# Sparse attention's head loop: the next head's low weights made in two pieces in two steps, its high weights cast ahead of the maxima

## The chip, the cores and the metric

One core of a Trainium2 chip. The metric is the device time of one execution in microseconds (us), given as a median over several runs. Engines are named as in the profile: PE is TensorE, ACT is ScalarE, DVE is VectorE, POOL is GpSimd, SP is SyncE (here it only issues transfers).

## What is computed

The program runs two layers of a hybrid network on 1024 tokens of width 256: sparse attention, feed-forward, dense attention, feed-forward, then linear attention, feed-forward, dense attention, feed-forward. The change is in the first, sparse attention, with 16 heads of 128 channels. Cut to what matters here:

```
q  = rope(rmsnorm(x @ Wq + bq))            # per head; lk likewise from Wlk, lv = x @ Wlv + blv
sc = where(causal, q @ ck.T / sqrt(D), NEG) # ck, cv: every 4 tokens pressed into one entry
tv, ti = top_k(sc, 8)                       # softmax over the 8 best entries, applied to cv
local  = softmax over a window of 128 tokens, q @ lk.T, applied to lv
out    = x + (mean of both, all heads) @ Wo + bo
```

So each head needs a projection of all tokens by a 256x384 matrix (q, lk and lv side by side), and every tile of tokens then goes through normalisation, rotation, scores, top 8, two softmaxes and the product with the values.

## The kernel before

The token axis has T = 8 tiles of 128 rows. The function `heads` runs one software pipeline over 16 heads x 8 tiles. A *step* n handles the projection of tile n and, in the same step, later stages of earlier tiles: the rotation of tile n-1, the transposes of tile n-2, scores and maxima of tile n-3, exponentials, sums and scaling of tile n-4, transposed probabilities of tile n-5, the product with the values of tile n-6. 16 steps make a pair of heads. Pair 0 is written out, pairs 1 to 6 are a hardware loop, pair 7 is written out, and a short tail of 7 steps drains the pipeline. Within a step each engine has a fixed order, written by hand, and engines wait for each other by semaphores.

The order of VectorE in a step: copy of the projection from PSUM with the bias added (L604); four rotations of tile n-1, two for each of q and lk (L613, L615); the choice of the picked entries of tile n-4 with their sum (L626), and the reciprocals of the sums (L630, L632); the maxima of tile n-3 (L639, L640, L643, L645). L604, L639, L640 and L645 read PSUM; L613, L615 and L626 read two tensors in SBUF.

The order of GpSimd in a step: one addition that completes the rotation of tile n-1 (L683), then the sum of squares of tile n plus a constant (L688) and its power -1/2 (L690). The rotation of tile n on VectorE, in the next step, waits for this power; the transposes on TensorE wait for L683.

The projection is made exact enough by splitting its weights into a high part `wp[0]`, rounded to fp32r, and a low part `wp[1]`, the rest. The trace calls the raw weights `a_w`, the parts `a_wh` and `a_wl`. One split serves one head and is prepared in the fifth step of the head before (n = 4 prepares head 1 of the pair, n = 12 head 0 of the next pair). VectorE casts the whole 128 x 768 tensor (K = 2 halves of 384 columns) at the very end of its step (`split_high`, L597). GpSimd waits for it at the end of its own step and subtracts, again the whole tensor in one instruction (`split_low`, L675):

```
                    if splits(n, pair, first, last):
                        split_high(*splits(n, pair, first, last))
```

The semaphore `split_ready` counts one for each split. TensorE waits for it at the first tile of each head (L514), and SyncE before it loads the next weights into the buffer (L498). SyncE also waits for the last tile of the head whose buffer it overwrites, by `qkv_ready` (L499). The first head's split is made by VectorE alone, ahead of the loop, in the function that compresses the entries.

Of the kernel before, what the change touches and what calls it, by code (L numbers as in the profile page):

```python
# [7 lines left out]
ALU = mybir.AluOpType  # L8
ACT = mybir.ActivationFunctionType
AX = mybir.AxisListType  # L10
F32 = mybir.dt.float32
# [7 lines left out]
T = S // P  # L19
K = D // P  # L20
# [251 lines left out]
def compress(nc, sem, d, a):  # L272
# [12 lines left out]
    with ExitStack() as ctx:  # L285
# [3 lines left out]
        w, mx, total = sb("w", [P, S]), sb("mx", [P, C]), sb("total", [P, C])  # L289
# [89 lines left out]
        @block.vector  # L379
        def _(dve):  # L380
            dve.wait_ge(wcmp_in, 32)
            nc.vector.tensor_copy(wcmp_wide[:], wcmp[:].rearrange("p (k o) -> p k o", o=1).to_broadcast([P, K, P])).then_inc(wide_ready, 1)

            dve.wait_ge(w_in[0], 32)
            nc.vector.tensor_copy(wp[0][:, 0], w_heads[:, 0]).then_inc(high_ready, 1)
            dve.wait_ge(high_ready, 1)
            nc.vector.tensor_tensor(wp[1][:, 0], w_heads[:, 0], wp[0][:, 0].bitcast(F32), ALU.subtract).then_inc(split_ready, 1)
            dve.wait_ge(logits_ready, 1)
            w4 = w[:].rearrange(by_four, r=RATIO)
            nc.vector.tensor_reduce(mx[:], w4, AX.X, ALU.max).then_inc(max_ready, 1)  # L390
            dve.wait_ge(max_ready, 1)
            over = [P, C, RATIO]
            nc.vector.tensor_tensor(w4, w4, mx[:].rearrange("p (c o) -> p c o", o=1).to_broadcast(over),
                                    ALU.subtract).then_inc(shifted, 1)
            dve.wait_ge(exp_ready, 1)
            nc.vector.tensor_reduce(total[:], w4, AX.X, ALU.add).then_inc(chain, 1)
            dve.wait_ge(chain, 1)
            nc.vector.reciprocal(total[:], total[:]).then_inc(chain, 1)
            dve.wait_ge(chain, 2)
            nc.vector.tensor_tensor(w4, w4, total[:].rearrange("p (c o) -> p c o", o=1).to_broadcast(over),  # L400
                                    ALU.mult).then_inc(weights_ready, 1)
            dve.wait_ge(weights_ready, 1)
            for k in range(K):
                nc.vector.tensor_tensor(prod[:, k, :], xnT[:, k, :], w[:], ALU.mult).then_inc(chain, 1)
            dve.wait_ge(chain, 4)
            nc.vector.tensor_reduce(entT[:], prod[:].rearrange("p k (c r) -> p k c r", r=RATIO), AX.X,
                                    ALU.add).then_inc(entries_ready, 1)
            dve.wait_ge(kv_done, 1)
            dve.wait_ge(wkv_in, 32)
            for c in range(CT):  # L410
                nc.vector.tensor_tensor(ckv[:, c, :], ps[:, 2 + c, 0:2 * DA], bkv[:], ALU.add).then_inc(kv_ready, 1)
            dve.wait_ge(rstd_ready, 1)
            dve.wait_ge(tables_ready, 1)
            for c in range(CT):
                nc.vector.scalar_tensor_tensor(rope[:, c, :], ckv[:, c, 0:DA], rs[:, c:c + 1], straight_c[:, c, :],
                                               ALU.mult, ALU.mult)
                last = nc.vector.scalar_tensor_tensor(
                    cross[:, c, :].rearrange("p (b c) -> p b c", b=2),
                    ckv[:, c, 0:ROT_A].rearrange("p (b c) -> p b c", b=2)[:, ::-1, :], rs[:, c:c + 1],
                    crossed_c[:, c, :].rearrange("p (b c) -> p b c", b=2), ALU.mult, ALU.mult)  # L420
            last.then_inc(rope_ready, 1)


def heads(nc, sem, d, a):
# [17 lines left out]
    with ExitStack() as ctx:  # L442
# [34 lines left out]
        def splits(n, pair, first, last):  # L477

            if n == SPLIT and not last:
                return 1, pair  # L480
            if n == T + SPLIT and not last and (not isinstance(pair, int) or pair < PAIRS - 1):
                return 0, pair + 1
            return None

        def live(n, first, last):

            return (n >= 0 or not first) and not (last and n >= 0)
# [5 lines left out]
        @block.sync  # L493
        def _(sp):

            with sp.Fori(1, PAIRS) as pair:
                for s in range(2):
                    sp.wait_ge(split_ready, 2 * pair - 1 + s)  # L498
                    sp.wait_ge(qkv_ready, PAIR * pair - PAIR + T * (s + 1))  # L499
                    h = pair * 2 + s  # L500
                    sp.dma_start(w[:, s], d["wqkv"][bass.ds(h, 1)].rearrange("o (k p) n -> (o p) k n", p=P)).then_inc(w_in[s], 16)
                    sp.dma_start(bias[:, s], d["bqkv"][bass.ds(h, 1), :].to_broadcast([P, 3 * DA])).then_inc(w_in[s], 16)

        @block.tensor
        def _(pe):
            pe.wait_ge(mask_in, 16)

            def pair_of_heads(pair, first=False, last=False):
                for n in steps(first, last):
                    i = pair * PAIR + n  # L510
                    if live(n, first, last):

                        if n % T == 0:
                            pe.wait_ge(split_ready, pair * 2 + n // T + 1)  # L514
                        if n >= 2 or not first:
                            pe.wait_ge(qkv_ready, i - 1)
                        passes = [(xs, ws, k) for xs, ws in products(xp, wp) for k in range(K)]
                        for e, (xs, ws, k) in enumerate(passes):
                            mm = nc.tensor.matmul(ps[:, PROJ + n % 2, 0:3 * DA], xs[:, k, n % T * P:(n % T + 1) * P],  # L519
                                                  ws[:, n // T, k, :], start=(e == 0), stop=(e == len(passes) - 1))  # L520
                        mm.then_inc(proj_done, 1)
# [69 lines left out]
        def _(dve):  # L591
            dve.wait_ge(tables_ready, 1)

            def split_high(s, pair):

                dve.wait_ge(w_in[s], pair * 32 + 32)
                nc.vector.tensor_copy(wp[0][:, s], w[:, s]).then_inc(high_ready, 1)  # L597

            def pair_of_heads(pair, first=False, last=False):
                for n in steps(first, last):  # L600
# [20 lines left out]
                    if live(m, first, last):  # L621

                        t = m % T
                        wide = end_col(t) - SPARSE
                        dve.wait_ge(exp_ready, i - 3)
                        nc.vector.scalar_tensor_tensor(probs[:, m % 2, SPARSE:SPARSE + wide], marked[:, m % 2, 0:wide],  # L626
                                                       PICKED / 2, expo[:, m % 2, 0:wide], ALU.is_ge, ALU.mult,
                                                       accum_out=sums[:, m % 2, 1:2]).then_inc(picked, 1)
                        dve.wait_ge(picked, i - 3)
                        nc.vector.tensor_scalar(sums[:, m % 2, :], sums[:, m % 2, :], 1e-9, 2.0, ALU.max, ALU.mult).then_inc(sums_ready, 1)  # L630
                        dve.wait_ge(sums_ready, i - 3)
                        nc.vector.reciprocal(recip[:, m % 2, :], sums[:, m % 2, :]).then_inc(recip_ready, 1)  # L632
                    m = n - 3
                    if live(m, first, last):

# [8 lines left out]
                                                ALU.mult, ALU.min)  # L644
                        nc.vector.match_replace(marked[:, m % 2, 0:hi - SPARSE], tops[:, m % 2, :], ps[:, bank, SPARSE:hi],  # L645
                                                PICKED).then_inc(stats_ready, 1)
                    if splits(n, pair, first, last):
                        split_high(*splits(n, pair, first, last))

            pair_of_heads(0, first=True)  # L650
            with dve.Fori(1, PAIRS - 1) as pair:
# [17 lines left out]

        @block.gpsimd  # L670
        def _(pool):
            def split_low(s, pair):

                pool.wait_ge(high_ready, pair * 2 + s + 1)
                nc.gpsimd.tensor_tensor(wp[1][:, s], w[:, s], wp[0][:, s].bitcast(F32), ALU.subtract).then_inc(split_ready, 1)  # L675

            def pair_of_heads(pair, first=False, last=False):
                for n in steps(first, last):
                    i = pair * PAIR + n
                    m = n - 1  # L680
                    if live(m, first, last):
                        pool.wait_ge(rope_ready, i)
                        nc.gpsimd.tensor_tensor(turn[:, m % 2, :, 0:ROT_A], turn[:, m % 2, :, 0:ROT_A], cross[:, m % 2],  # L683
                                                ALU.add).then_inc(turn_ready, 1)
                    if live(n, first, last):

                        pool.wait_ge(squares_ready, i + 1)
                        nc.gpsimd.tensor_tensor(ms[:, n % 2, :], ssq[:, n % 2, :], eps[:], ALU.add).then_inc(ms_ready, 1)  # L688
                        pool.wait_ge(ms_ready, i + 1)
                        nc.gpsimd.tensor_tensor(rs[:, n % 2, :], ms[:, n % 2, :], half_power[:], ALU.pow).then_inc(rstd_ready, 1)  # L690
                    if splits(n, pair, first, last):
                        split_low(*splits(n, pair, first, last))

            pair_of_heads(0, first=True)
            with pool.Fori(1, PAIRS - 1) as pair:
# [1716 lines left out]
```

## Time and profile before

| | |
|---|---|
| median of 3 runs | 1556.89 us (1555.49 to 1557.96) |
| profiled execution | 1555.36 us, span 1553.8 us, mean granted clock 0.926 |
| PE | busy 1350.4 us, 87% of the span |
| DVE | 987.2 us, 64% |
| ACT | 884.2 us, 57% |
| POOL | 488.4 us, 31% |
| the head loop | from about 60 to 520 us |

The shares are averages over stages with different limits; only the head loop is touched by the change. The span is the time between the first and the last instruction of the profiled execution; 1.56 us of its time lie around it. A busy PE is not PE at its peak: ends of matmuls are modelled, and neighbours overlap a little. A timeline row has its start, its duration, engine, line and tensors; brackets hold the time that the engine sat idle before it, and what it waited for.

### The profile page before, as it was taken

The page shows a single profiled execution, that of the slowest core. Times are in us where ns is not written, and L with a number is a line of the kernel's source. Part 1 is how long each engine was busy: PE and PEld are TensorE (multiplying, and loading weights), DVE is VectorE, ACT ScalarE, POOL GpSimd, SP SyncE. Part 2 cuts the span into 40 slices and gives each one's busy share as a digit, 9 for nine tenths or more (in the row PEclk, how much of TensorE's full clock was granted, in tenths as well). Part 3 has the DMA queues.
Part 4 walks back from the last instruction along what each step waited for, and adds up shares of the span by engine and source line. Part 5 has one row for each costly group of instructions (what it writes and reads, how often), then busy time and mean ns, then how long its engine had stood idle before and what let it go on. Part 6 is the DMA issues. An engine that isn't in the chain of part 4 may idle for free. (4 is left out here: it accounts for less than half of the span.)

```text
span 1553.8 us, 27460 instructions
## 1 busy us (share of the span) xinstructions
PE 1350.4 (87%) x9166; PEld 1004.6 (65%) x9166; DVE 987.2 (64%) x3022; ACT 884.2 (57%) x2570; POOL 488.4 (31%) x856
## 2 busy tenths in 40 slices
PE   2599999999999895896789999798799898899889
PEld 1488888889889783695444444486455675445467
DVE  4699999999999514435468996323257345777241
ACT  2288888888888601421457778441675423557631
POOL 3244444444444122344330000344012341123343
PEclk9799999999999997997969999998899798789899
DMA  4010010010000002100000000001100100000000
GB/s 172 4 32 16 16 30 15 15 30 15 15 31 2 1 0 86 69 0 7 1 1 2 2 2 2 1 1 40 58 1 2 41 1 7 2 2 3 2 1 28
DMA packets 20355, 29.51 MB, mean 19 GB/s; under 512 B 3984, under 2 KB 17056, under 8 KB 19872
## 3 DMA queue, kind: packets, MB, share of 16 engines
q1 hardware_dynamic: 20256, 28.23, 5.6%
q8 instruction: 58, 0.95, 0.3%
q14 instruction: 41, 0.34, 0.1%
HBM read 26.91 MB, written 1.05 MB: 18 GB/s over the span
## 5 line engine op out<-in xcount | busy, mean ns | idle before, releaser
L2108 ACT ACTIVATE arena<-ps 128x512 f32<-128x512 f32 (+3 forms) x384 | 184.4, 582 | 57.6 <-PE ps L1842 57.3
L1961 DVE TENSOR_REDUCE btlow<-ps 128x1 f32<-128x512 f32 x256 | 159.4, 684 | 43.8 <-PE ps L1833 43.7
L753 ACT ACTIVATE h_probs<-h_probs,h_recip 128x256 f32<-128x256 f32 (+1 forms) x256 | 107.8, 468 | 36.8 <-DVE h_recip L632 33.0
L683 POOL TENSOR_TENSOR xn<-xn,h_cross 128x128 f32<-128x128 f32 x128 | 65.5, 511 | 196.9 <-DVE h_cross L615 196.9
L613 DVE SCALAR_TENSOR_TENSOR xn<-h_qkv,h_rs,arena 128x128 f32<-128x128 f32 x256 | 107.9, 422 | 2.3 <-POOL h_rs L690 2.3
L690 POOL TENSOR_TENSOR h_rs<-h_ms,a_power 128x2 f32<-128x2 f32 x128 | 90.7, 709 | 10.0
L538 PE MATMUL ps<-ident,h_probs 128*128 128x128 f32 x432 | 72.4, 283 | 19.1 <-ACT h_probs L753 18.2
L1833 PE MATMUL ps<-btst 48*128 48x512 f32 x256 | 82.2, 465 | 3.0 <-ACT btst L2071 0.8
L519 PE MATMUL ps<-a_wh,xl 128*128 128x384 f32 x256 | 83.4, 407 | 0.9 <-PEq L285 0.9
L744 ACT ACTIVATE xn<-h_qkv 128x128 f32<-128x128 f32 x256 | 78.7, 324 | 4.6 <-DVE h_qkv L604 4.6
L727 ACT ACTIVATE h_probs<-ps,h_negmax 128x256 f32<-128x256 f32 (+1 forms) x128 | 58.9, 460 | 34.1 <-DVE xn L645 33.4
L939 PE MATMUL ps<-xh,f_gul 128*128 128x512 f32 x224 | 72.5, 406 | 5.7 <-PEq L2134 2.4
L228 ACT ACTIVATE xh<-ps 128x256 fp32r<-128x256 f32 x40 | 15.4, 384 | 108.5 <-PE ps L219 108.3
L1958 DVE CUSTOM_DVE_ANT_0 ctmasked<-ps,c_future 128x128 f32<-128x128 f32 (+3 forms) x128 | 56.9, 487 | 30.0 <-PE ps L1833 29.9
L550 PE MATMUL ps<-h_probsT,h_qkv 128*128 128x128 f32 x480 | 74.6, 275 | 0.5 <-ACT h_ctxT L720 0.5
L1911 PE MATMUL ps<-arena,bv 128*17 128x256 f32 x1024 | 72.4, 397 | 2.7 <-ACT arena L2108 2.7
L565 PE MATMUL ps<-h_qkT 128*128 128x128 f32 x480 | 74.2, 274 | 0.0
L604 DVE TENSOR_TENSOR h_qkv<-ps,a_bias 128x384 f32<-128x384 f32 x128 | 70.3, 549 | 5.8 <-PE ps L519 5.8
L565 PEld LDWEIGHTS ps<-h_qkT 128*128 128x128 f32 x480 | 71.1, 191 | 3.2
L939 PE MATMUL ps<-xl,f_guh 128*128 128x512 f32 x224 | 71.6, 402 | 0.0
L939 PE MATMUL ps<-xh,f_guh 128*128 128x512 f32 x224 | 71.6, 402 | 0.0
L615 DVE SCALAR_TENSOR_TENSOR h_cross<-h_qkv,h_rs,a_crossed 128x64 f32<-128x64 f32 x256 | 71.2, 278 | 0.0
(412 smaller groups left out, 3642.3 us busy)
## 6 DMA issues: line engine op xcount, KB each, us to landing
a_w<-in_wqkv SPq DMA_DIRECT2D x16, 384.0 KB, 3.1
a_bias<-in_bqkv SPq DMA_DIRECT2D x16, 192.0 KB, 3.3
a_wo<-in_wo SPq DMA_DIRECT2D x1, 2048.0 KB, 11.8
f_raw<-in_w_gu SPq DMA_DIRECT2D x4, 512.0 KB, 9.9
i_gu<-in_wq_gu SPq DMA_DIRECT2D x1, 1408.0 KB, 6.1
arena<-in_b_win SPq DMA_DIRECT2D x1, 1280.0 KB, 6.5
x<-in_x SPq DMA_DIRECT2D x1, 1024.0 KB, 5.3
a_mask<-in_mask_a SPq DMA_DIRECT2D x1, 1024.0 KB, 8.7
```

The source lines that it names most:

```text
L519: mm = nc.tensor.matmul(ps[:, PROJ + n % 2, 0:3 * DA], xs[:, k, n % T * P:(n % T + 1) * P], ws[:, n // T, k, :], start=(e == 0), stop=(e = ...
L538: mm = nc.tensor.transpose(ps[:, PFLIP + m % 2, b * P:(b + 1) * P], probs[:, m % 2, b * P:(b + 1) * P], ident[:])
L550: mm = nc.tensor.matmul(ps[:, CTX, 0:P], value, probsT[:, m % 2, b * P:(b + 1) * P], start=(b == blocks(t)[0]), stop=(b == blocks(t)[-1]))
L565: nc.tensor.matmul(ps[:, bank, b * P:(b + 1) * P], q, qkT[:, (m - 1 + b) % KV_RING, 1, :], start=False, stop=False)
L613: nc.vector.scalar_tensor_tensor(turn[:, m % 2, j, :], row, r, straight[:, j, m % T, :], ALU.mult, ALU.mult)
L690: nc.gpsimd.tensor_tensor(rs[:, n % 2, :], ms[:, n % 2, :], half_power[:], ALU.pow).then_inc(rstd_ready, 1)
L744: ins = nc.scalar.activation(sq[:, n % 2, j, :], qkv[:, n % V_RING, j * DA:(j + 1) * DA], ACT.Square, accum_out=ssq[:, n % 2, j:j + 1])
L753: ins = nc.scalar.activation(probs[:, m % 2, c0:c1], probs[:, m % 2, c0:c1], ACT.Copy, scale=recip[:, m % 2, j:j + 1])
L939: last = nc.tensor.matmul(ps[:, bank + i % 2, :], ws[:, k, columns], xs[:, k, n * BANK:(n + 1) * BANK], start=(e == 0), stop=(e == len(pas ...
L1833: nc.tensor.matmul(ps[:, bank, 0:wide], st[rows(h, ROWS), h // 2, 0, t * P:(t + 1) * P], st[rows(h, ROWS), h // 2, 1, c * BANK:c * BANK + ...
L1961: nc.vector.tensor_reduce(tops[:, h, t, c:c + 1], scores, AX.X, ALU.max).then_inc(piece_read, 1)
L2108: nc.scalar.activation(probs[b % PROBS][:, e, c0:BANK], ps[:, bank_of("st", i), c0:BANK], ACT.Exp, scale=float(DH) ** -0.5).then_inc(exp_r ...
```

## The change

Three edits go together. First, `split_high` moves from the end of VectorE's step to the place between the reciprocal of the sums (L632) and the maxima (L639). Second, GpSimd's subtraction is cut at the middle into two pieces of 384 columns: piece 0 stands where the whole one stood, piece 1 at the same place one step later, at n = 5 and n = 13. Third, `split_ready` now counts pieces, so the waits ask for K times as many, and the first split, which stays whole, adds K at once.

```
-            nc.vector.tensor_tensor(wp[1][:, 0], w_heads[:, 0], wp[0][:, 0].bitcast(F32), ALU.subtract).then_inc(split_ready, 1)
+            nc.vector.tensor_tensor(wp[1][:, 0], w_heads[:, 0], wp[0][:, 0].bitcast(F32), ALU.subtract).then_inc(split_ready, K)
...
+        def late_splits(n, pair, first, last):
+
+            return splits(n - 1, pair, first, last) if n else None
+
...
-                    sp.wait_ge(split_ready, 2 * pair - 1 + s)
+                    sp.wait_ge(split_ready, (2 * pair - 1 + s) * K)
...
-                            pe.wait_ge(split_ready, pair * 2 + n // T + 1)
+                            pe.wait_ge(split_ready, (pair * 2 + n // T + 1) * K)
...
                         nc.vector.reciprocal(recip[:, m % 2, :], sums[:, m % 2, :]).then_inc(recip_ready, 1)
+                    if splits(n, pair, first, last):
+                        split_high(*splits(n, pair, first, last))
                     m = n - 3
...
-                    if splits(n, pair, first, last):
-                        split_high(*splits(n, pair, first, last))
...
-            def split_low(s, pair):
+            def split_low(k, s, pair):
 
                 pool.wait_ge(high_ready, pair * 2 + s + 1)
-                nc.gpsimd.tensor_tensor(wp[1][:, s], w[:, s], wp[0][:, s].bitcast(F32), ALU.subtract).then_inc(split_ready, 1)
+                nc.gpsimd.tensor_tensor(wp[1][:, s, k], w[:, s, k], wp[0][:, s, k].bitcast(F32), ALU.subtract).then_inc(split_ready, 1)
...
-                        split_low(*splits(n, pair, first, last))
+                        split_low(0, *splits(n, pair, first, last))
+                    if late_splits(n, pair, first, last):
+                        split_low(1, *late_splits(n, pair, first, last))
```

Line numbers behind the added function grow by 4, those of the maxima by 6. How the order moves, first on VectorE at the end of step n = 4, from the choice of the picked entries to the qkv copy of the next step; before:

```order
L626 SCALAR_TENSOR_TENSOR h_probs,h_sums<-xn,h_expo 128x128
L630 TENSOR_SCALAR h_sums<-h_sums 128x2
L632 RECIPROCAL h_recip<-h_sums 128x2
L639 TENSOR_REDUCE h_negmax<-ps 128x1
L640 MAX h_tops<-ps 128x8
L643 TENSOR_SCALAR h_negmax<-h_tops 128x1
L645 MATCH_REPLACE xn<-h_tops,ps 128x128
L597 CAST a_wh<-a_w 128x768
L604 TENSOR_TENSOR h_qkv<-ps,a_bias 128x384
```

and with the change:

```order
L630 SCALAR_TENSOR_TENSOR h_probs,h_sums<-xn,h_expo 128x128
L634 TENSOR_SCALAR h_sums<-h_sums 128x2
L636 RECIPROCAL h_recip<-h_sums 128x2
L601 CAST a_wh<-a_w 128x768
L645 TENSOR_REDUCE h_negmax<-ps 128x1
L646 MAX h_tops<-ps 128x8
L649 TENSOR_SCALAR h_negmax<-h_tops 128x1
L651 MATCH_REPLACE xn<-h_tops,ps 128x128
L608 TENSOR_TENSOR h_qkv<-ps,a_bias 128x384
```

The cast has moved in front of the four instructions of the maxima; nothing else on VectorE has.

On GpSimd, in the steps n = 4 and n = 5 of the hardware loop (the ISA row is the wait for the cast, REGISTER_ALU works out the count of a wait); before:

```order
L683 TENSOR_TENSOR xn<-xn,h_cross 128x2x64
L687 REGISTER_ALU
L688 TENSOR_TENSOR h_ms<-h_ssq,a_eps 128x2
L690 TENSOR_TENSOR h_rs<-h_ms,a_power 128x2
L674 ISA
L675 TENSOR_TENSOR a_wl<-a_w,a_wh 128x768
L683 TENSOR_TENSOR xn<-xn,h_cross 128x2x64
L687 REGISTER_ALU
L688 TENSOR_TENSOR h_ms<-h_ssq,a_eps 128x2
L690 TENSOR_TENSOR h_rs<-h_ms,a_power 128x2
```

and with the change:

```order
L687 TENSOR_TENSOR xn<-xn,h_cross 128x2x64
L691 REGISTER_ALU
L692 TENSOR_TENSOR h_ms<-h_ssq,a_eps 128x2
L694 TENSOR_TENSOR h_rs<-h_ms,a_power 128x2
L678 ISA
L679 TENSOR_TENSOR a_wl<-a_w,a_wh 128x384
L687 TENSOR_TENSOR xn<-xn,h_cross 128x2x64
L691 REGISTER_ALU
L692 TENSOR_TENSOR h_ms<-h_ssq,a_eps 128x2
L694 TENSOR_TENSOR h_rs<-h_ms,a_power 128x2
L679 TENSOR_TENSOR a_wl<-a_w,a_wh 128x384
```

The subtraction of 768 columns has become two of 384, with the additions and powers of step n = 5 between them.

## Rows read from the trace of the kernel before

**Rows 1.** Busy time by stretch: the head loop, and a feed-forward stretch of dense matmuls.

```profile
core 0: us, PE busy (x) PEld busy (x) DVE busy (x) ACT busy (x) POOL busy (x), PEclk, DMA share, GB/s
60.00:520.00 460.00, 432.62 (x3096) 400.76 (x3096) 434.66 (x1774) 388.37 (x1502) 207.08 (x397) 1.00 0.06 18
640.00:680.00 40.00, 40.00 (x188) 33.41 (x186) 16.20 (x18) 20.80 (x33) 18.55 (x16) 1.00 0.07 29
```

**Rows 2.** Timeline of DVE in steps n = 4, 5, 6 of a head with a split.

```profile
447.29 0.55 DVE L604 TENSOR_TENSOR h_qkv<-ps,a_bias 128x384 f32<-128x384 f32 x1
...
449.93 0.42 DVE L639 TENSOR_REDUCE h_negmax<-ps 128x1 f32<-128x256 f32 x1 [0.43 <-PE ps L567]
...
450.94 0.55 DVE L597 CAST a_wh<-a_w 128x768 fp32r<-128x768 f32 x1
451.40 0.55 DVE L604 TENSOR_TENSOR h_qkv<-ps,a_bias 128x384 f32<-128x384 f32 x1
451.87 1.67 DVE L613 SCALAR_TENSOR_TENSOR xn<-h_qkv,h_rs,arena 128x128 f32<-128x128 f32 x1
...
454.12 0.27 DVE L626 SCALAR_TENSOR_TENSOR h_probs<-xn,h_expo 128x128 f32<-128x128 f32 x1
...
455.84 0.55 DVE L604 TENSOR_TENSOR h_qkv<-ps,a_bias 128x384 f32<-128x384 f32 x1
...
458.97 0.55 DVE L604 TENSOR_TENSOR h_qkv<-ps,a_bias 128x384 f32<-128x384 f32 x1
```

**Rows 3.** Timeline of POOL in the same steps.

```profile
451.56 1.82 POOL L675 TENSOR_TENSOR a_wl<-a_w,a_wh 128x768 fp32r<-128x768 f32 x1 [0.93 <-DVE a_wh L597]
454.27 0.45 POOL L683 TENSOR_TENSOR xn<-xn,h_cross 128x128 f32<-128x128 f32 x1 [0.88 <-DVE h_cross L615]
```

**Rows 4.** Timeline of PE in the same steps: the transposes of the rotated tile.

```profile
454.78 0.44 PE L529 MATMUL ps<-ident,xn 128*128 128x128 f32 x2 [0.61 <-POOL xn L683]
```

**Rows 5.** The line L675 over the whole execution (ns: least, median, most).

```profile
L675 POOL TENSOR_TENSOR a_wl<-a_w,a_wh x15: 1816/1821/1841, 71.4 to 480.8; 128x768 fp32r<-128x768 f32 x15
```

**Rows 6.** Timeline of DVE, steps n = 11 to 15 of pair 7, without a split.

```profile
503.93 0.42 DVE L626 SCALAR_TENSOR_TENSOR h_probs<-xn,h_expo 128x256 f32<-128x256 f32 x1
...
505.66 0.55 DVE L604 TENSOR_TENSOR h_qkv<-ps,a_bias 128x384 f32<-128x384 f32 x1
...
507.72 0.17 DVE L632 RECIPROCAL h_recip<-h_sums 128x2 f32<-128x2 f32 x1
508.31 0.42 DVE L639 TENSOR_REDUCE h_negmax<-ps 128x1 f32<-128x256 f32 x1 [0.42 <-PE ps L567]
...
509.37 0.56 DVE L604 TENSOR_TENSOR h_qkv<-ps,a_bias 128x384 f32<-128x384 f32 x1
509.84 0.34 DVE L613 SCALAR_TENSOR_TENSOR xn<-h_qkv,h_rs,arena 128x128 f32<-128x128 f32 x1
...
512.57 0.56 DVE L604 TENSOR_TENSOR h_qkv<-ps,a_bias 128x384 f32<-128x384 f32 x1
513.05 0.34 DVE L613 SCALAR_TENSOR_TENSOR xn<-h_qkv,h_rs,arena 128x128 f32<-128x128 f32 x1
...
515.71 0.55 DVE L604 TENSOR_TENSOR h_qkv<-ps,a_bias 128x384 f32<-128x384 f32 x1
```

**Rows 7.** Timeline of POOL in the same steps.

```profile
504.09 0.58 POOL L683 TENSOR_TENSOR xn<-xn,h_cross 128x128 f32<-128x128 f32 x1 [1.82 <-DVE h_cross L615]
...
508.02 0.20 POOL L688 TENSOR_TENSOR h_ms<-h_ssq,a_eps 128x2 f32<-128x2 f32 x1 [0.36 <-ACT xn L744]
508.30 0.71 POOL L690 TENSOR_TENSOR h_rs<-h_ms,a_power 128x2 f32<-128x2 f32 x1
...
511.73 0.71 POOL L690 TENSOR_TENSOR h_rs<-h_ms,a_power 128x2 f32<-128x2 f32 x1
```

**Rows 8.** Transfers by line: size of one, median us from issue to landing.

```profile
a_w<-in_wqkv SPq DMA_DIRECT2D x16, 384.0 KB, 3.1
```

**Rows 9.** Groups by form: another subtraction on POOL, of 512 columns; busy us, mean ns.

```profile
L1020 POOL TENSOR_TENSOR f2hl<-f2h,f2hh 128x512 fp32r<-128x512 f32 x16 | 20.6, 1291 | 25.7 <-ACT f2hh L977 25.7
```

## The prediction, made before the changed kernel was run

> **What bounds the kernel now.** I read the windows first. From 60 to 520 us, where the head loop runs, TensorE is busy 432.62 of 460 us and VectorE 434.66, at a granted clock of 1.00 [rows 1]: two engines are nearly full, so it matters which of them waits for the other, and where. Then I read VectorE's timeline over the steps that the change touches. I call a step from one qkv copy (L604) to the next, and A, B and C the steps n = 4, 5, 6 of a head (n = 12, 13, 14 for the second head of a pair). In [rows 2] A runs from 447.29 to 451.40 (4.11 us), B to 455.84 (4.44), C to 458.97 (3.13). In A, VectorE waits 0.43 us for the scores before the maxima (L639), and only after the maxima casts the high halves (L597, 0.55 us). In B its first rotation (L613) takes 1.67 us. The reader should lay this beside GpSimd's row [rows 3]: the subtraction for the low halves (L675) runs from 451.56 for 1.82 us, to 453.38, and L613 ends at 453.54, 0.16 after it. L604, which started at 451.40, overlapped the same subtraction and kept its 0.55. L604 reads PSUM and one SBUF tensor, L613 two SBUF tensors. TensorE shows the delay later: it waits 0.61 us for the rotated tile [rows 4].
>
> The pattern occurs 15 times, always near 1.82 us [rows 5]: two heads in pairs 0 to 6, one in pair 7. The second head of pair 7 prepares nothing, so its steps show what A, B and C take without any split [rows 6]: A from 505.66 to 509.37, 3.71 us, B to 512.57, 3.20, C to 515.71, 3.14; L613 takes 0.34 there, so the stall in B is 1.33. The 0.42 us wait for the scores is still there. The split therefore costs 0.40 us in A, 1.24 in B and nothing in C: **1.64 us per head, 24.6 us for 15**. That is the most the change can return.
>
> **The change, part by part.** I carry the times of [rows 6, 7] forward, since there nothing else disturbs the three steps.
>
> *The cast ahead of the maxima.* L632 ends at 507.89, the scores come at 508.31. VectorE is empty between. The cast was issued at 450.94 and L604 followed at 451.40 [rows 2], so it takes 0.46 us of VectorE's issue time; placed at about 507.81 it ends at 508.36 and the maxima can be issued at 508.27, before the scores are there. The cover is that wait for TensorE; without it the cast would cost the 0.40 us again. Behind the moved cast stand the maxima, and behind these ScalarE's exponentials; none starts later. The cast's own wait for its load is also moved ahead of the maxima; that load (3.1 us to land, [rows 8]) is issued once the previous user of its buffer is finished, four steps of over 3 us before, so it waits for nothing. Gain in A: 0.40.
>
> *What the cast does to GpSimd.* Until now it ran while GpSimd was idle; now GpSimd's L688 (508.02, 0.20 us) falls inside it [rows 7]. No row shows a cast beside a GpSimd operation. The bounds are no hold-up, and a hold-up to the cast's end. The nearest row: L683 takes 0.58 us where it follows VectorE's L626 of 0.42, and 0.45 where L626 takes 0.27 [rows 2, 3, 6, 7]; its end moves with L626's. So GpSimd is held by VectorE too, and I take the hold-up: L688 ends about 0.20 after the cast, 508.56 instead of 508.22, and L690 ends at 509.35 instead of 509.01.
> The Trainium skill ("SBUF — State Buffer", section "Who interferes with whom") counts a cast among the operations that can take the port pair shared with GpSimd, and says that the one that issues first keeps it for its whole length; this speaks against where the cast now stands. By it the sum is the one below; without the hold-up it is the first rival's.
>
> *The two pieces.* A piece is 128x384. GpSimd's 128x512 subtraction to the same type takes 1.29 us and the 128x768 one 1.82 [rows 5, 9]; a straight line through both gives 1.02 us for 384 (two of them 2.05, so 0.23 more work on an engine that is busy 207 of 460 us). The bounds are half of 1.82, 0.91, and the 512 row itself, 1.29. Piece 0 starts 0.07 after L690, the spacing of such rows, so it runs from 509.42 to 510.44, beside maxima and L604, which read PSUM. Only its tail meets L613: that ends 0.16 after the piece, 510.60, where it would have ended at 510.18. **Stall in B 0.42** (0 to 0.69 by the bounds). Piece 1 comes in B behind L683, L688 and L690, which ends at 512.44 [rows 7]: it runs from 512.51 to 513.53, L613 of C ends at 513.69 instead of 513.39. **Stall in C 0.30** (0.19 to 0.57). The stall in B does not enlarge it, as all of GpSimd's chain in B follows VectorE's L615 and moves with it. Next in GpSimd's queue is L683 of the next step, which waits for L615 anyway. SyncE's wait on the later count is one step later than before, but the load behind it also waits for the end of the head, three steps further on; TensorE needs the second count at the next head, two steps on. Both cost nothing.
>
> *The first split.* Pair 0's first head: in the pipeline's start no such hole stands before the maxima, so I count no gain in A there.
>
> *Sum.* Per split 0.40 + 1.24 - 0.42 - 0.30 = 0.92 us; 14 of them 12.9, the first 0.5: **13.4 us**. VectorE is the engine that paces B and C then, and TensorE keeps up: in [rows 6] it runs the same three steps at 10.05 us where I forecast 10.8. The profiled execution took 1555.36 us, 1553.8 of it span; 13.4 less is 1542.0. It lies 1.5 under the median of the runs, 1556.89; from that median I get **1543.5 us**.
>
> **The rivals.**
> *GpSimd is not held by the cast.* L690 stays at 509.01, piece 0 ends at 510.10, L613 at 510.26: stall 0.08 in B. Per split 1.26, in all 18.5: 1538.4 us. For it: the cast reads one tensor; against: it moves twice the columns of L604 in the same 0.55 us [rows 2], and so asks more of the memory than L626, which did hold GpSimd.
> *The hole closes.* If scores come sooner once TensorE no longer stalls, the cast pays its 0.40 in A: 0.52 per split, 7.8 in all, 1549.1 us. Against it: the hole is 0.42 in the head without a split as well [rows 6]; it is the length of a chain that starts at VectorE's own reciprocal.
> *The stall only moves.* If a piece loses the race against L613, it waits for VectorE's four rotations and L626, about 1.2 us, and then stands in front of L683 and L690, on which L613 of the next step waits: some 0.7 per piece, 0.24 left per split, about 3 us in all: 1553.5, no change. Piece 0 is due 0.42 and piece 1 0.54 ahead of L613's issue, which speaks against it.
> The same section of the Trainium skill says that issue order alone decides who blocks, so by it this is a matter of those margins.
> *Slower: the clock.* The place is the head loop itself, which now runs at 1.00. Should the denser work bring TensorE to its lower level (1.2 instead of 2.4 GHz), each microsecond there loses half of its work: 27 us at the low level eat the 13.4, 33 make the kernel slower by 0.2% (1560.0), and 40 would give 1563.5 us. Against it: from 640 to 680 us TensorE was busy 40.00 of 40 us at 1.00 [rows 1].
>
> **How the numbers follow.** Forecast 0.65, no hold-up 0.20, hole closed 0.08, stall moved 0.04, clock 0.03. A measurement of this kernel can tell about 0.2%, 3.1 us, from no change. The first three are faster by more: 0.93. The fourth is the same, 0.04; the clock is slower, 0.03. The unknown prices alone, all low (0.91 us pieces, no hold-up: 0 and 0.19), give 21.4 us, 1535.5; all high (0.69 and 0.57) 5.3, 1551.6. Both ends at once are unlikely, so the range takes the first rival and the second and a little beyond: 1537 to 1550.
>
> **What would show it.** In the profile after: the 15 casts ahead of L639's successor, and the wait before it gone; first rotations of about 0.76 us in B and 0.64 in C; 30 subtractions of 1.02; L688 in A stretched to some 0.5 us; A, B, C near 3.7, 3.6, 3.4. Wrong would be: L688 of A at 0.20 (first rival), A near 4.1 (second), C with a rotation that waits for L690 (third), a clock under 1.00 between 60 and 510 us (fourth).

## The result

The changed kernel takes 1536.66 us (median of 4 runs, 1529.63 to 1539.35) where the kernel before takes 1557.01 (median of 4): 20.35 us less. The recorded ratio of the runs is 0.9871 with a 95% interval of 0.9849 to 0.9892; the two medians alone give 0.9869. The forecast was 1543.5 in a range from 1537 to 1550. The direction was right; the gain was half as large again as the 13.4 us forecast, and the time lies 0.3 us outside the range. The four runs scatter by far more than 0.3, but the loop's own length, which follows, misses the forecast clearly.

All of the gain is in the head loop. From the start of the first qkv copy to that of the last it took 457.53 us before (58.18 to 515.71) and takes 436.57 now. These are the first and the last such copy in VectorE's timeline after the change, with line numbers grown by 4 (L608 was L604):

```profile
59.17 0.56 DVE L608 TENSOR_TENSOR h_qkv<-ps,a_bias 128x384 f32<-128x384 f32 x1 [4.51 <-PE ps L523]
...
495.74 0.55 DVE L608 TENSOR_TENSOR h_qkv<-ps,a_bias 128x384 f32<-128x384 f32 x1
```

That is 20.96 us. The profiled execution itself is only 16.0 us shorter (1539.35 against 1555.36): the loop began 1.0 us later, and behind it 1041.9 us are left to the span's end, against 1038.1 before, over stages in which the change touches nothing. Over the nine profiled executions of this case that rest lies anywhere between 1035.5 and 1042.1 us, so the loop's own length is the better gauge below.

The windows of the loop after the change, the answer to [rows 1]:

```profile
core 0: us, PE busy (x) PEld busy (x) DVE busy (x) ACT busy (x) POOL busy (x), PEclk, DMA share, GB/s
60.00:500.00 440.00, 428.69 (x3100) 402.22 (x3099) 419.55 (x1774) 389.59 (x1506) 212.22 (x413) 1.00 0.06 19
```

TensorE is now busy 97% of the stretch, up from 94%, and its clock is still 1.00.

VectorE's timeline over the steps A, B and C of a head, the answer to [rows 2] (here L617 was L613, L601 was L597, L636 was L632, L645 was L639):

```profile
402.39 0.55 DVE L608 TENSOR_TENSOR h_qkv<-ps,a_bias 128x384 f32<-128x384 f32 x1
...
404.44 0.17 DVE L636 RECIPROCAL h_recip<-h_sums 128x2 f32<-128x2 f32 x1
404.56 0.56 DVE L601 CAST a_wh<-a_w 128x768 fp32r<-128x768 f32 x1
405.05 0.42 DVE L645 TENSOR_REDUCE h_negmax<-ps 128x1 f32<-128x256 f32 x1
...
406.11 0.56 DVE L608 TENSOR_TENSOR h_qkv<-ps,a_bias 128x384 f32<-128x384 f32 x1
406.58 0.50 DVE L617 SCALAR_TENSOR_TENSOR xn<-h_qkv,h_rs,arena 128x128 f32<-128x128 f32 x1
...
409.39 0.55 DVE L608 TENSOR_TENSOR h_qkv<-ps,a_bias 128x384 f32<-128x384 f32 x1
409.86 0.47 DVE L617 SCALAR_TENSOR_TENSOR xn<-h_qkv,h_rs,arena 128x128 f32<-128x128 f32 x1
...
412.65 0.55 DVE L608 TENSOR_TENSOR h_qkv<-ps,a_bias 128x384 f32<-128x384 f32 x1
```

A takes 3.72 us, B 3.28, C 3.26. The wait of 0.43 us ahead of the maxima is gone, the cast lies in its place. The first rotation of B takes 0.50 us instead of 1.67, that of C 0.47 instead of 0.34.

GpSimd's timeline beside it, the answer to [rows 3, 7] (L692 was L688, L694 was L690, L679 was L675), and its line of subtractions over the whole execution, the answer to [rows 5]:

```profile
404.76 0.41 POOL L692 TENSOR_TENSOR h_ms<-h_ssq,a_eps 128x2 f32<-128x2 f32 x1 [0.38 <-ACT xn L750]
405.25 0.71 POOL L694 TENSOR_TENSOR h_rs<-h_ms,a_power 128x2 f32<-128x2 f32 x1
405.93 1.00 POOL L679 TENSOR_TENSOR a_wl<-a_w,a_wh 128x384 fp32r<-128x384 f32 x1
...
408.23 0.19 POOL L692 TENSOR_TENSOR h_ms<-h_ssq,a_eps 128x2 f32<-128x2 f32 x1
408.50 0.71 POOL L694 TENSOR_TENSOR h_rs<-h_ms,a_power 128x2 f32<-128x2 f32 x1
409.18 1.00 POOL L679 TENSOR_TENSOR a_wl<-a_w,a_wh 128x384 fp32r<-128x384 f32 x1
```

```profile
L679 POOL TENSOR_TENSOR a_wl<-a_w,a_wh x30: 997/1002/1009, 71.9 to 464.7; 128x384 fp32r<-128x384 f32 x30
```

Three things are to be seen. L692 of A takes 0.41 us instead of 0.20, and ends at 405.17, 0.05 after the cast. A piece starts 0.03 us *before* the recorded end of the power ahead of it (405.96, 409.21), while the power starts 0.08 after the L692 that it waits for. And a first rotation ends 0.15 us after its piece (407.08 after 406.93, 410.33 after 410.18).

### The profile page after: what moved, and what is told of

It reads as the page before. It is cut to its first block and busy times, and to the rows that moved or that the text cites. A ratio compares the mean times of both kernels' runs of the same rounds, so it can differ in the third digit from the quotient of the medians.

```text
span 1537.6 us, 27483 instructions
## 1 busy us (share of the span) xinstructions
PE 1352.3 (88%) x9166; PEld 1009.2 (66%) x9166; DVE 971.4 (63%) x3022; ACT 886.0 (58%) x2570; POOL 492.7 (32%) x871
## 5 line engine op out<-in xcount | busy, mean ns | idle before, releaser
L694 POOL TENSOR_TENSOR h_rs<-h_ms,a_power 128x2 f32<-128x2 f32 x128 | 90.9, 710 | 10.0
L617 DVE SCALAR_TENSOR_TENSOR xn<-h_qkv,h_rs,arena 128x128 f32<-128x128 f32 x256 | 92.6, 362 | 2.3 <-POOL h_rs L694 2.3
L523 PE MATMUL ps<-a_wh,xl 128*128 128x384 f32 x256 | 83.2, 406 | 0.9 <-PEq L285 0.9
L608 DVE TENSOR_TENSOR h_qkv<-ps,a_bias 128x384 f32<-128x384 f32 x128 | 70.4, 550 | 5.8 <-PE ps L523 5.8
```

Of the source, the lines that this page charges most:

```text
L617: nc.vector.scalar_tensor_tensor(turn[:, m % 2, j, :], row, r, straight[:, j, m % T, :], ALU.mult, ALU.mult)
```

## The experiments

From these rows I formed a theory for the sizes: the cast holds GpSimd only to the cast's own end; a subtraction follows the power at once, since it waits for nothing of it; a rotation that meets a subtraction ends 0.15 us after it; a step otherwise takes what it took without a split. Seven runs were made. Where a ratio is given, it is the recorded one of 4 executions against 7 of the kernel before on the same chip, with its 95% interval. Lengths of A, B and C are those of one head of the hardware loop.

**The change again**, without an edit.

> The changed kernel once more, in five rounds, to size the gain. Theory: the gain is made in the head loop, some 1.43 us for each split (A 3.71, B 3.28, C 3.25 us), 20 to 21 us in all, so the ratio is near 0.987 again and the loop is shorter by 21 us in this trace too. Rival: part of the 20 us came from stages behind the loop, whose clock differs from run to run; then the ratio falls back towards 0.991, the 13.4 us of the prediction.

Ratio 0.9867 (0.9841 to 0.9893), median 1536.22 us. The loop took 436.63 us in this trace, 0.06 from the first one; A, B and C were 3.70, 3.30 and 3.26. So the gain is the loop's, and it repeats.

**The cast alone**: the kernel before with

```
                         nc.vector.reciprocal(recip[:, m % 2, :], sums[:, m % 2, :]).then_inc(recip_ready, 1)
+                    if splits(n, pair, first, last):
+                        split_high(*splits(n, pair, first, last))
                     m = n - 3
...
-                    if splits(n, pair, first, last):
-                        split_high(*splits(n, pair, first, last))
```

> Only the cast moves; the subtraction stays whole. Theory (the subtraction starts as soon as the power ahead of it ends, the cast holds L688 only to its own end, the rotation ends 0.15 us after the subtraction): A 3.71, the whole subtraction ends some 0.98 us after the rotation would have, B about 4.10, C 3.13; gain 0.74 us for each split, 10 to 11 us. Rival (the prediction's own terms, subtraction 0.07 after the power and the power 0.34 late): the rotation 1.22 late, B 4.4, gain 0.44 for each split, 6 us.

Ratio 0.9920 (0.9902 to 0.9938), loop 446.67 us, 10.86 less than before; A 3.71, B 4.11, C 3.13. In its timeline the whole subtraction and the rotation beside it are:

```profile
412.95 1.81 POOL L675 TENSOR_TENSOR a_wl<-a_w,a_wh 128x768 fp32r<-128x768 f32 x1
...
413.59 1.32 DVE L613 SCALAR_TENSOR_TENSOR xn<-h_qkv,h_rs,arena 128x128 f32<-128x128 f32 x1
```

The rotation is 0.98 us longer than its 0.34 and ends at 414.91, 0.15 after the subtraction. The rival, which kept the prediction's terms, asked for 1.22 and 6 us. Even with the whole subtraction, the earlier place returns half of the gain: 0.41 in A, where the cast fills the wait, and 0.33 in B, as the subtraction starts that much sooner against the rotation.

**The pieces alone**: the change with the two cast lines put back behind the maxima.

```
-                    if splits(n, pair, first, last):
-                        split_high(*splits(n, pair, first, last))
                     m = n - 3
...
                                                 PICKED).then_inc(stats_ready, 1)
+                    if splits(n, pair, first, last):
+                        split_high(*splits(n, pair, first, last))
```

> Only the subtraction is cut in two; the cast stays behind the maxima. Theory: A 4.11 as before; piece 0 starts 0.07 after the cast and ends 0.35 after the rotation would have, so the first rotation of B is 0.50 late, B about 3.62; piece 1 as in the change, C 3.25; gain 0.70 us for each split, 10 to 11 us. With the cast alone at 10 to 11 the two halves then add up to the change. Rival: the halves are no sum, because the cast's place frees the time in which piece 0 hides; then the pieces alone give under 5 us.

Ratio 0.9928 (0.9907 to 0.9949), loop 447.41 us, 10.12 less than before; A 4.12, B 3.63, C 3.26. Piece 0 and the rotation:

```profile
414.46 1.00 POOL L679 TENSOR_TENSOR a_wl<-a_w,a_wh 128x384 fp32r<-128x384 f32 x1 [0.94 <-DVE a_wh L601]
414.77 0.85 DVE L617 SCALAR_TENSOR_TENSOR xn<-h_qkv,h_rs,arena 128x128 f32<-128x128 f32 x1
```

The two halves add up: 10.86 and 10.12 are 20.98, the change gives 20.96. The rival, that they depend on each other, fell. The stalls in B show why: the rotation is 1.33 us too long before, 0.98 with the cast moved, 0.51 with the pieces, 0.16 with both. Each half takes its own share off, as long as some of the stall is left.

**Three pieces**: the change with the 768 columns cut into three, for n = 4, 5, 6 and 12, 13, 14; all counts of `split_ready` become three a split.

```
-                nc.gpsimd.tensor_tensor(wp[1][:, s, k], w[:, s, k], wp[0][:, s, k].bitcast(F32), ALU.subtract).then_inc(split_ready, 1)
+                part = slice(k * (K * 3 * DA // 3), (k + 1) * (K * 3 * DA // 3))
+                low, raw, high = (a[:, s].rearrange("p k n -> p (k n)")[:, part] for a in (wp[1], w, wp[0]))
+                nc.gpsimd.tensor_tensor(low, raw, high.bitcast(F32), ALU.subtract).then_inc(split_ready, 1)
...
-                    if splits(n, pair, first, last):
-                        split_low(0, *splits(n, pair, first, last))
-                    if late_splits(n, pair, first, last):
-                        split_low(1, *late_splits(n, pair, first, last))
+                    for late in range(3):
+                        if late_splits(n, late, pair, first, last):
+                            split_low(late, *late_splits(n, late, pair, first, last))
```

> The change with three pieces of 256 columns in three steps instead of two of 384. Theory: a piece takes about 0.73 us and ends 0.26 us before the rotation would have, too early to hold it; all first rotations 0.34, B 3.1 to 3.2, C 3.13, the third step unchanged; 0.2 us for each split or 3 us below the change. Rival (a piece costs VectorE something wherever it lies, by its number): three stalls of about 0.1, no gain against two pieces.

Loop 433.39 us, 3.2 less than the change; A 3.70, B 3.21, C 3.13. In its timeline piece 0 and the first rotation of B read:

```profile
402.67 0.74 POOL L681 TENSOR_TENSOR a_wl<-a_w,a_wh 128x256 fp32r<-128x256 f32 x1
...
403.31 0.34 DVE L617 SCALAR_TENSOR_TENSOR xn<-h_qkv,h_rs,arena 128x128 f32<-128x128 f32 x1
```

They still overlap, by 0.10 us, but the piece is over early enough to cost nothing: 403.41 and 0.15 are 403.56, and the rotation ends at 403.65 by itself. The step after C does show a first rotation of 0.44, since the third piece runs there; its length is 3.61 as before. That stall is covered by a wait: from the end of the reciprocal to the maxima, which wait for TensorE's scores, 0.02 us pass there, where 0.11 passed in the kernel before. Whole time: ratio 0.9865 (0.9839 to 0.9892), median 1534.06 us. It has the shortest loop of the versions that compute everything, but over whole times it can't be told from the change.

**The cast one place earlier still**:

```
                                                        accum_out=sums[:, m % 2, 1:2]).then_inc(picked, 1)
+                        if splits(n, pair, first, last):
+                            split_high(*splits(n, pair, first, last))
                         dve.wait_ge(picked, i - 3)
...
-                    if splits(n, pair, first, last):
-                        split_high(*splits(n, pair, first, last))
```

> The change with the cast one place earlier still: between the choice of the picked entries and the reciprocals of their sums, so that it no longer meets GpSimd's L688 (L692 in the changed kernel), but falls on GpSimd's addition (L687). Theory (whoever holds the port makes the other wait): L692 of A back at 0.20, piece 0 some 0.2 us earlier, no stall of the first rotation of B; in exchange the cast waits for the addition, 0.2 to 0.35 us longer than its 0.55, the reciprocals come 0.5 to 0.8 us later, and A grows if the maxima are pushed past the scores: A 3.7 to 4.0, B 3.2, C 3.25, loop within 3 us of the change. Rival (the cast does not contend, L692 took 0.41 us for another reason, such as the register's wait ahead of it): L692 stays at 0.41, the cast stays at 0.55.

Ratio 0.9881 (0.9864 to 0.9897), loop 435.81 us; A 3.71, B 3.21, C 3.28. The timeline of GpSimd and VectorE in A and B, merged by start:

```profile
403.12 0.45 POOL L687 TENSOR_TENSOR xn<-xn,h_cross 128x128 f32<-128x128 f32 x1 [1.20 <-DVE h_cross L619]
403.17 0.82 DVE L601 CAST a_wh<-a_w 128x768 fp32r<-128x768 f32 x1
...
403.94 0.19 POOL L692 TENSOR_TENSOR h_ms<-h_ssq,a_eps 128x2 f32<-128x2 f32 x1 [0.36 <-ACT xn L750]
...
404.89 1.01 POOL L679 TENSOR_TENSOR a_wl<-a_w,a_wh 128x384 fp32r<-128x384 f32 x1
...
405.76 0.34 DVE L617 SCALAR_TENSOR_TENSOR xn<-h_qkv,h_rs,arena 128x128 f32<-128x128 f32 x1
```

L692 is back at 0.19 and the first rotation of B at 0.34; the cast, issued 0.05 us after GpSimd's addition had begun, takes 0.82 instead of 0.56. So cast and GpSimd do keep each other waiting, in both directions. The rival, that the 0.41 of L692 had another reason, fell.

**Eight columns**: the change with each piece cut to 8 columns from the third head on, so that low parts of heads 2 to 15 are left out.

```
-                nc.gpsimd.tensor_tensor(wp[1][:, s, k], w[:, s, k], wp[0][:, s, k].bitcast(F32), ALU.subtract).then_inc(split_ready, 1)
+                c = 3 * DA if isinstance(pair, int) and pair == 0 else 8
+                nc.gpsimd.tensor_tensor(wp[1][:, s, k, 0:c], w[:, s, k, 0:c], wp[0][:, s, k, 0:c].bitcast(F32), ALU.subtract).then_inc(split_ready, 1)
```

> The change with each piece cut to 8 columns from the third head on, so that the low parts of heads 2 to 15 are left out (stale ones of heads 0 and 1 are used). Theory: what the two pieces still cost is 0.08 in B and 0.12 in C; without their length the rotations are 0.34, B 3.20, C 3.14, and the loop is as long as with three pieces, 433.4 us. Rival (something else of the split, such as the waits or the cast, still costs time in the loop): the loop falls below 433.

Loop 433.66 us (one execution, 1532.84 us); A 3.71, B 3.21, C 3.14. With the subtraction all but gone the loop is no shorter than with three full pieces, 433.39, so three pieces hide the whole of it.

**Memsets in place of the subtraction**, in the kernel before:

```
-                nc.gpsimd.tensor_tensor(wp[1][:, s], w[:, s], wp[0][:, s].bitcast(F32), ALU.subtract).then_inc(split_ready, 1)
+                nc.gpsimd.tensor_tensor(wp[1][:, s, 0, 0:8], w[:, s, 0, 0:8], wp[0][:, s, 0, 0:8].bitcast(F32), ALU.subtract)
+                nc.gpsimd.memset(wp[1][:, s, 0, 8:3 * DA].bitcast(F32), 0.0)
+                nc.gpsimd.memset(wp[1][:, s, 1].bitcast(F32), 0.0).then_inc(split_ready, 1)
```

> The kernel before, with the subtraction kept for 8 columns and the other 760 set to zero by two memsets, which write SBUF and read nothing: the low parts of all heads but the first are left out. Theory (VectorE's rotation, which reads two SBUF tensors, waits for a GpSimd operation that reads SBUF): the first rotation of B 0.34 us although memsets of 0.4 to 0.6 us each run beside it, B 3.1 to 3.2, A 4.11. Rival (any work on GpSimd holds the rotation): the rotation ends 0.15 after the last memset, 0.7 to 1.1 us long, B 3.5 to 3.9.

Loop 437.58 us (one execution, 1532.77 us); A 4.12, B 3.12, C 3.13. GpSimd and VectorE in B:

```profile
406.47 0.20 POOL L675 TENSOR_TENSOR a_wl<-a_w,a_wh 128x8 fp32r<-128x8 f32 x1 [0.93 <-DVE a_wh L597]
406.61 0.41 POOL L676 MEMSET a_wl<- 128x376 f32 x1
406.77 0.34 DVE L613 SCALAR_TENSOR_TENSOR xn<-h_qkv,h_rs,arena 128x128 f32<-128x128 f32 x1
406.96 0.42 POOL L677 MEMSET a_wl<- 128x384 f32 x1
```

The rotation runs beside both memsets in its 0.34 us. So a busy GpSimd does not hold VectorE as such: its subtraction, which reads SBUF, does, and a memset, which only writes, does not. The Trainium skill ("SBUF — State Buffer", section "Who interferes with whom") says just this of a VectorE instruction with two SBUF inputs; the trace agrees, with 0.34 beside the memsets and 1.67 beside the subtraction [rows 2]. The kernel also shows that B takes VectorE 3.12 us when TensorE is ahead, as it is after a longer A: its projection for the next step ends at 409.07, 0.36 us before the copy L604 that reads it (409.43). The 3.20 of the head without a split contains 0.08 us of waiting for TensorE.

## Why the prediction was wrong

*The place and the kind of the gain* were right: the cast in the wait for the scores, most of the subtraction off the rotation of B, a small stall in C, an unchanged clock. The gain in A was forecast as 0.40 and is 0.40 (4.12 to 3.72).

*The hold-up of L688 by the cast* was right in kind and too large: 0.34 forecast, 0.21 measured. I had let L688 end 0.20 after the cast, which no row asked for; it ends 0.05 after it. L683, from which I judged, held the right price. It takes 0.46 us also where no L626 runs beside it (at 61.65 us), so its 0.45 was no hold-up; only its 0.58 was, and there it ended 0.32 after L626 [rows 6, 7], 0.14 less than its own length. By that, L688 of 0.20 would have been put 0.06 after the cast.

*The start of a piece* was the second error: 0.07 after the power, "the spacing of such rows". The spacing I used is that of two instructions of which the second waits for the first. The piece waits for nothing of the power, and starts 0.03 before its recorded end, 0.10 earlier than forecast. The trace of before held such a pair as well: in step B of the head in [rows 3], GpSimd's L688 begins at 454.68, 0.04 before the end of L683 (454.72), for which it does not wait.

*The length of a piece* was good: 1.02 forecast, 1.00 measured. *The end of a rotation*, 0.16 after the piece, was 0.15.

*Stall in B, 0.42*, is the step that failed. The rotation is 0.16 longer: 0.13 of the difference is the hold-up, 0.10 the start, 0.02 the length, 0.01 the rotation's end. Then I added the stall to 3.20, as if VectorE alone paced B; the text says that VectorE "is the engine that paces B and C then". Those 3.20 held 0.08 of waiting for TensorE, which a stall covers first: B is 3.28. A stall of 0.42 became a cost of 0.08. TensorE's scores and projection in B show the wait, first in the head without a split before, then in the changed kernel (L571 was L567, L523 was L519):

```profile
511.10 0.39 PE L567 MATMUL ps<-a_ckT,h_qkT 128*128 128x128 f32 x2
...
512.02 0.51 PE L519 MATMUL ps<-a_wh,xh 128*128 128x384 f32 x2
```

```profile
407.84 0.39 PE L571 MATMUL ps<-a_ckT,h_qkT 128*128 128x128 f32 x2
...
408.77 0.51 PE L523 MATMUL ps<-a_wh,xh 128*128 128x384 f32 x2
```

Without a split, the maxima start 0.04 us after the scores end (511.53 after 511.49), and the next copy 0.04 after the projection (512.57 after 512.53): VectorE takes both as soon as they come. In the changed kernel they start 0.18 and 0.11 after (408.41 after 408.23, 409.39 after 409.28): VectorE is now the later of the two. With three pieces the copy follows the projection by 0.04 again, and B is 3.21.

*Stall in C, 0.30*, was too large as well: 0.13 in the rotation, 0.12 in the step. Here TensorE covers almost nothing. Of the difference of 0.17, the start and the length account for 0.12. The remaining 0.05 came from my claim that GpSimd's chain in B moves as a whole with VectorE: in the head without a split L688 of B starts 0.07 after ScalarE's squares end (511.45 after 511.38), so it waited for them; in the changed kernel they end at 408.12, and L692 starts at 408.23, right behind GpSimd's own addition. A stalled VectorE gives ScalarE the time to have them ready.

*The sum*: 0.40 + 1.24 - 0.08 - 0.12 is 1.44 us per split against 0.92; 14 of these are 20.2. *The first split* gave 1.0 instead of 0.5, with B of 3.12 and C of 3.46 against 4.45 and 3.13. Together 21.2, where the loop measured 20.96. Of the 0.52 us per split that were missing, the early start of both pieces makes 0.20, the smaller hold-up 0.13, the cover by TensorE 0.08.

*The rivals.* "GpSimd is not held by the cast" hit the cost of B, 0.08, by luck: the cast does hold GpSimd, the rotation is 0.16 late, and TensorE's wait covers half of it. Its time, 1538.4, is the nearest of all, because it makes up for the late start of the pieces by dropping the hold-up. The hole did not close, no piece lost its race, the clock stayed at 1.00.

*The range.* The text worked out 1535.5 for all prices low and then cut the range at 1537, as both ends at once seemed unlikely. But the errors were not independent draws around a middle: hold-up, start, length and end were each taken on the late side, so they all fell on one side. The measured gain comes close to that low end although the hold-up did happen; what made up for it, the early start and TensorE's wait, had no bounds in the text.

What stays open is the time behind the loop. It took 1038.1, 1041.9 and 1040.0 us in the profiled executions of the kernel before, of the change and of the change again. An earlier end of the loop alone does not lengthen it: with the memsets the loop ends where it does in the change (at 495.8 and 495.7 us), and the rest took 1035.5, the least of all; with three pieces the loop ends at 491.9, and the rest took 1038.7. TensorE's mean granted clock over that rest was 0.89 in the two executions with the longest one (1041.9, and 1042.1 with the cast one place earlier still), 0.90 in the other seven. Why it differs is not shown.

## What to carry to other kernels

When an operation on one engine holds an operation on another, as GpSimd's subtraction held VectorE's rotation, what counts is the tail that reaches past the start of the operation held. Cut it so that each part fits beside work that it does not hold, here the maxima and the qkv copy: two parts left a cost of 0.2 us per split, three left none. Fit prices like "starts after" from pairs of rows with the same dependence as the pair in question, and before adding a stall to a step, look whether that step also waits for a third engine, which covers the first part of it. An engine's wait for another is a place for work that nobody awaits at once: the cast cost VectorE 0.40 us at one place and nothing at another, four instructions ahead.

## What the runs showed of the hardware that I had not expected

In these traces GpSimd starts an independent instruction 0.03 us before the recorded end of the one ahead, but a dependent one 0.08 after it. An operation that is held by one of the other engine pays less than the wait and its length together: the 0.34 us rotation ends 0.15 after the subtraction that held it, L692 of 0.20 ends 0.05 after the cast, and the cast of 0.56 ends 0.42 after the addition (403.99 against 403.57). On GpSimd the subtraction took 0.20 us for 8 columns, 0.74 for 256, 1.00 for 384 and 1.81 for 768.
